# An attention block on one core: output bias moved off TensorE, set-up of the first image reordered

## The edit

The first image's output bias is formed by GpSimd (projection weights times the value bias, broadcast by a DMA) and ScalarE (sum along the free axis), and the 32 narrow matmuls of `out_shift` go. The second hop of the maxima is issued one product earlier on TensorE and ahead of x's block sums on VectorE. `x0_low` runs in the order in which the products use its blocks. In the first image the two rows of t have separate buffers (row 0 in the space of the query and value weights), GpSimd sums both rows before `u_low`, and VectorE's and ScalarE's orders change. In later images the low half of the second row is made in two pieces.

```diff
+        def tc(b, r, i):
+            if apart(b) and r == 0:
+                return w_q[:, i, :]
+            return tmp[:, (3, 4, 5, 10)[i], :]
+        def t_blocks(b, r):
+            return w_q[:, 0:3, :] if apart(b) and r == 0 else tmp[:, 3:6, :]
+        def ts(b, r):
+            return w_v if apart(b) and r == 0 else tmp[:, 6:10, :]
...
@@ sync
+                    sp_eng.wait_ge(b_sq, 3)
+                    sp_eng.dma_start(vec[:, 0, :], qkv_b[2 * C:3 * C].partition_broadcast(P)).then_inc(bv_in, 16)
...
+                        if b[1] == 0 and j == 0 and h == 0:
+                            sp_eng.wait_ge(ob_sum, CT)
...
@@ gpsimd
-                for kind, i in FRONT:
+                for kind, i in (FRONT_0 if b[1] == 0 else FRONT):
...
+                if b[1] == 0:
+                    pool.wait_ge(bv_in, 16)
+                    for t in range(CT):
+                        g.tensor_tensor(w_p[:, t, :], w_p[:, t, :], vec[:, 0, :], ALU.mult).then_inc(ob_prod, 1)
...
@@ scalar
-                for i in range(CT):
-                    out_bias(b, i)
+                if b[1] > 0:
+                    for i in range(CT):
+                        out_bias(b, i)
                 s_first(b, 1)
+                if b[1] == 0:
+                    for t in range(CT):
+                        act.wait_ge(ob_prod, t + 1)
+                        a.activation(w_p[:, t, :], w_p[:, t, :], ACT.Copy, accum_out=obr[:, t:t + 1]).then_inc(ob_sum, 1)
                 exps(b, 0)
...
+                if b[1] == 0:
+                    act.wait_ge(ob_ready, 1)
+                    for i in range(CT):
+                        out_bias(b, i)
                 exps(b, 3)
...
@@ vector
-                for p in range(2):
-                    dve.wait_ge(xhi_done, p + 1)
-                    v.tensor_tensor(xl[:, p, 0:3, :], xf2[:, p, 0:3, :], xh[:, p, 0:3, :], ALU.subtract).then_inc(x0_lo, 1)
-                dve.wait_ge(xhi_done, 4)
-                for s in (4, 5, 3, 6):
-                    v.tensor_tensor(xl[:, :, s, :], xf2[:, :, s, :], xh[:, :, s, :], ALU.subtract).then_inc(x0_lo, 1)
+                for s in (slice(0, 1), slice(4, 5), slice(5, 6), slice(3, 4), slice(1, 3), slice(6, 7)):
+                    dve.wait_ge(xhi_done, 2 if s.start < 3 else 4)
+                    for p in range(2) if s.stop - s.start > 1 else (slice(0, 2),):
+                        ins = v.tensor_tensor(xl[:, p, s, :], xf2[:, p, s, :], xh[:, p, s, :], ALU.subtract)
+                    ins.then_inc(x0_lo, 1)
...
-            x_sums(0)
             dve.wait_ge(am_turned, 1)
             link(v.tensor_reduce(amt[:, :], bank[1][0:3, 0:P], axis=AX.X, op=ALU.max))
             v.tensor_scalar(amd[:, :], ident[0:3, 0:3], amt[:, 0:1], None, ALU.mult).then_inc(am_diag, 1)
+            x_sum_of(0, 0)
...
-            x_sums(1)
+            for k in range(1, 4):
+                x_sum_of(0, k)
+            for k in range(4):
+                x_sum_of(1, k)
             a_low(0)
             x0_low()
...
-                for k in range(3):
-                    t_part(b, 0, k)
                 if first:
                     b_scale()
                     a_low(1)
-                t_part(b, 0, 3)
-                t_part(b, 0, 4)
-                if first:
+                    for k in range(5):
+                        t_part(b, 0, k)
+                    b_low()
+                    for k in range(5):
+                        t_part(b, 1, k)
+                    for k in range(3):
+                        u_part(b, 0, k)
                     t_low(b, 0, 0)
+                else:
+                    for k in range(5):
+                        t_part(b, 0, k)
                     for k in range(3):
-                        t_part(b, 1, k)
-                    b_low()
-                    for k in range(3, 5):
-                        t_part(b, 1, k)
-                    out_shift()
-                for k in range(3):
-                    u_part(b, 0, k)
-                t_low(b, 0, 1 if first else 0)
+                        u_part(b, 0, k)
+                    t_low(b, 0, 0)
...
@@ tensor
-            pe.wait_ge(wpt_read, CT)
             pe.wait_ge(at_read, CT)
             for t in range(CT):
                 for o in range(CT):
-                    if t == 0 and o == 2:
+                    if t == 0:
+                        pe.wait_ge(wpt_read, o + 1)
+                    if t == 0 and o == 1:
                         pe.wait_ge(am_diag, 1)
                         mm(bank[1][:, P:P + 3], ones[0:3, :], amd[:, :], start=True, stop=True).then_inc(am_full, 1)
...
-            def out_shift(half):
-                pe.wait_ge(bm_read, 1)
-                for t in range(2 * half, 2 * half + 2):
-                    for o in range(CT):
-                        ins = mm(ps_vb[:, t:t + 1], w_pt[:, o, t * P:t * P + P], b_v[:, o:o + 1],
-                                 start=(o == 0), stop=(o == CT - 1))
-                ins.then_inc(vo_full, 1)
...
-                        if first:
-                            out_shift(i)
```

More of the change, by code:

```diff
@@ L140, in attention_block_kernel @@
         obias = sb("obias", [P, CT])
+        obr = sb("obr", [P, CT])
         mx = sb("mx", [P, SJ, 2, 2])
@@ L158, in xf @@
             return top[:, NP * p:NP * p + NP, :]
-        et, tf = tmp[:, 0:3, :], tmp[:, 3:11, :]
+        et = tmp[:, 0:3, :]
         def srow(j, h):
@@ L185, in attention_block_kernel, with apart @@
         w_pt = w_k
+        C11, C21, C22, C12 = range(4)
+        S1, S2, S3, S4 = range(4)
+        T_LO = 2 * TR + 1
+        def apart(b):
+            return b[1] == 0
+        def tc(b, r, i):
[6 more added lines that the diff above has]
+            return w_v if apart(b) and r == 0 else tmp[:, 6:10, :]
         bs = mid[:, 0:8 * BW].rearrange("p (k s n) -> p k s n", k=2, n=BW)
@@ L191, in attention_block_kernel @@
         ps_small = pb("ps_small")
-        ps_va, ps_vb, ps_vc = ps_small[:, 16:32], ps_small[:, 32:48], ps_small[:, 48:48 + 6 * CT]
+        ps_va, ps_vc = ps_small[:, 16:32], ps_small[:, 48:48 + 6 * CT]
         vrow_in, vcol_full, vcol_ready = sem("vrow_in"), sem("vcol_full"), sem("vcol_ready")
@@ L203, in attention_block_kernel @@
         at_read, wpt_read, bt_read = sem("at_read"), sem("wpt_read"), sem("bt_read")
-        vec_ready, vec_full, vo_full = sem("vec_ready"), sem("vec_full"), sem("vo_full")
+        vec_ready, vec_full = sem("vec_ready"), sem("vec_full")
+        bv_in, ob_prod, ob_sum, ob_ready = sem("bv_in"), sem("ob_prod"), sem("ob_sum"), sem("ob_ready")
         am_ready, am_full, bm_full = sem("am_ready"), sem("am_full"), sem("bm_full")
@@ L335, in t_sums @@
                 wait(pool, ev["t_dve"], PER["t_dve"], b, 5 * r + 5)
[L336 to L339, removed]
+                if r > 0 and not apart(b):
+                    wait(pool, t_lo, T_LO, b, 2 * r)
+                f = ts(b, r)
+                g.tensor_tensor(f[:, S1, :], tc(b, r, C12), tc(b, r, C22), ALU.add).then_inc(t_sum, 1)
+                g.tensor_tensor(f[:, S3, :], tc(b, r, C11), tc(b, r, C12), ALU.subtract).then_inc(t_sum, 1)
                 wait(pool, t_sum, 4 * TR, b, 4 * r + 1)
-                g.tensor_tensor(tf[:, 4, :], tf[:, 3, :], tf[:, 0, :], ALU.subtract).then_inc(t_sum, 1)
+                g.tensor_tensor(f[:, S2, :], f[:, S1, :], tc(b, r, C11), ALU.subtract).then_inc(t_sum, 1)
                 wait(pool, t_sum, 4 * TR, b, 4 * r + 3)
-                g.tensor_tensor(tf[:, 6, :], tf[:, 1, :], tf[:, 4, :], ALU.subtract).then_inc(t_sum, 1)
+                g.tensor_tensor(f[:, S4, :], tc(b, r, C21), f[:, S2, :], ALU.subtract).then_inc(t_sum, 1)
             def u_low(b, j):
@@ L434, in t_c11 @@
                 wait(act, full["t"], NP * TR, b, NP * r + 5)
-                if r > 0:
+                if r > 0 and not apart(b):
                     wait(act, t_sum, 4 * TR, b, 4 * r - 1)
-                    wait(act, t_lo, 2 * TR, b, 2 * r - 1)
-                a.activation(tf[:, 0, :], bk(b, "t", r, 1)[:, :], ACT.Identity, bias=ta[:, r:r + 1]).then_inc(ev["t_act"], 1)
+                    wait(act, t_lo, T_LO, b, 2 * r - 1)
+                a.activation(tc(b, r, C11), bk(b, "t", r, 1)[:, :], ACT.Identity, bias=ta[:, r:r + 1]).then_inc(ev["t_act"], 1)
             def t_high(b, r, k):
@@ L443, in t_high @@
                     wait(act, ev["t_dve"], PER["t_dve"], b, 5 * r + 4)
-                    a.activation(th[:, r, 0:3, :], tf[:, 0:3, :], ACT.Copy, scale=FT).then_inc(t_hi, 1)
+                    a.activation(th[:, r, 0:3, :], t_blocks(b, r), ACT.Copy, scale=FT).then_inc(t_hi, 1)
                 else:
                     wait(act, t_sum, 4 * TR, b, 4 * r + 4)
-                    a.activation(th[:, r, 3:NP, :], tf[:, 3:NP, :], ACT.Copy, scale=FT).then_inc(t_hi, 1)
+                    a.activation(th[:, r, 3:NP, :], ts(b, r), ACT.Copy, scale=FT).then_inc(t_hi, 1)
             def u_first(b, j):
@@ L562, in one @@
                     b_high()
```

(83 more changed lines are left out.)

## What the kernel has to compute

```python
def _L0_conv_ref(x, gamma, beta, qkv_w, qkv_b, proj_w, proj_b):   # x: 16 x 512 x 32 x 32, fp32
    hn = _group_norm(x, gamma, beta)                               # 32 groups
    qkv = jnp.einsum('bchw,oc->bohw', hn, qkv_w) + qkv_b[None, :, None, None]
    q, k, v = jnp.split(qkv, 3, axis=1)                            # each to (b, 1024, 512)
    attn = jax.nn.softmax(jnp.einsum('bnc,bmc->bnm', q, k) * scale, axis=-1)
    out = jnp.einsum('bnm,bmc->bnc', attn, v)
    out = out.transpose(0, 2, 1).reshape(b, c, h, w)
    out = jnp.einsum('bchw,oc->bohw', out, proj_w) + proj_b[None, :, None, None]
    return x + out
```

## The kernel as it stood

| what | us |
|---|---|
| median of three runs | 1892.45 (1891.75 to 1893.0) |
| profiled execution, its time | 1891.33 |
| profiled execution, span | 1889.5 |
| TensorE busy | 1875.3 |
| VectorE busy | 1239.7 |
| ScalarE busy | 900.1 |
| GpSimd busy | 628.8 |

### Profiler output for the unedited kernel

The page is one execution under the profiler, slowest core; times in us unless marked ns, Lnnn a source line. Parts: engine busy times, 40 slices in busy tenths (PEclk is TensorE's granted clock), DMA queues, the critical chain, the costliest instruction groups (busy, mean ns, idle before and its releaser), DMA issues.

```text
span 1889.5 us, 25717 instructions
## 1 busy us (share of the span) xinstructions
PE 1875.3 (99%) x9995; PEld 984.8 (52%) x9995; DVE 1239.7 (66%) x2397; ACT 900.1 (48%) x1194; POOL 628.8 (33%) x402
## 2 busy tenths in 40 slices
PE   8999999999999999999999999999999999999999
PEld 3644546455464644546455464554646445464554
DVE  7785766757566666765757667575666667657462
ACT  5553544535455353554525445354553535546251
POOL 3613234331343314334132343313433143342320
PEclk9999999999999999999999999999999999999999
DMA  4054250623506135161532606235061351615234
GB/s 178 23 94 130 45 155 25 139 85 64 160 17 157 51 70 154 26 164 34 95 129 45 155 24 144 80 64 160 17 157 51 70 154 27 164 34 94 85 45 111
DMA packets 350841, 173.66 MB, mean 92 GB/s; under 512 B 274920, under 2 KB 340480, under 8 KB 350720
## 3 DMA queue, kind: packets, MB, share of 16 engines
q1 hardware_dynamic: 350672, 172.02, 37.6%
q10 hardware_dynamic: 48, 0.01, 0.0%
HBM read 71.32 MB, written 33.55 MB: 56 GB/s over the span
## 4 chain that ended last, share of the span: by engine, by line
PE 96%; DVE 2%; POOL 0%; ACT 0%; issue 0%; DMA 0%; ACTq 0%; DVEq 0%
PE bank L1036 32%; PE bank L1038 32%; PE bank L1037 32%; PE bank L1178 1%; DVE top L738 0%; DVE st L647 0%; PE bank L1151 0%; POOL tmp L343 0%; DVE bl L935 0%; DMA vrow<-in_L_conv_proj_b 0%; POOL uu L348 0%; DVE bl L939 0%; DVE amx L868 0%; PE ps_small L1132 0%; PE ps_small L1128 0%
## 5 line engine op out<-in xcount | busy, mean ns | idle before, releaser
L1037 PE MATMUL bank<-ptl,uu 128*128 128x512 f16 x1024 | 388.1, 379 | 0.0
L1038 PE MATMUL bank<-pth,uu 128*128 128x512 f16 x1024 | 388.1, 379 | 0.0
L1036 PE MATMUL bank<-pth,uu 128*128 128x512 f16 x1024 | 388.1, 379 | 0.0
L1036 PE MATMUL bank<-xh,top 128*128 128x512 f16 x896 | 339.6, 379 | 1.1 <-DVE top L738 1.1
L1038 PE MATMUL bank<-xh,top 128*128 128x512 f16 x896 | 339.6, 379 | 0.0
L1037 PE MATMUL bank<-xl,top 128*128 128x512 f16 x896 | 339.6, 379 | 0.0
L354 POOL TENSOR_TENSOR top<-top 128x512 f32<-128x512 f32 x30 | 60.8, 2028 | 606.1 <-ACT top L415 606.1
L1036 PE MATMUL bank<-bh,xh 128*128 128x257 f16 x896 | 244.8, 273 | 0.8 <-DVE bl L939 0.7
L1038 PE MATMUL bank<-bh,xl 128*128 128x257 f16 x896 | 244.3, 273 | 0.0
L1037 PE MATMUL bank<-bl,xh 128*128 128x257 f16 x896 | 244.0, 272 | 0.0
L813 DVE SCALAR_TENSOR_TENSOR mid<-tmp,rsc,mid 128x1024 f16<-128x1024 f32 x128 | 179.0, 1408 | 45.5 <-ACT mid L497 45.5
(11 more groups left out here) (178 smaller groups left out, 2763.2 us busy)
## 6 DMA issues: line engine op xcount, KB each, us to landing
ob<-in_x SPq DMA_DIRECT2D x128, 256.0 KB, 3.5
out<-ob SPq DMA_DIRECT2D x128, 256.0 KB, 3.2
xs<-in_x SPq DMA_DIRECT2D x15, 2048.0 KB, 8.9
pth<-in_L_conv_qkv_w SPq DMA_DIRECT2D x8, 256.0 KB, 5.2
xs<-in_x SPq DMA_DIRECT2D x4, 512.0 KB, 7.9
pth<-mid SPq DMA_TRANSPOSE x128, 3.3
ptl<-mid SPq DMA_TRANSPOSE x128, 3.3
ptl<-in_L_conv_proj_w SPq DMA_DIRECT2D x1, 1024.0 KB, 10.7
```

The costliest lines, as they stand in the source:

```text
L1036: mm(dst, wh, mh, start=(start and k == 0), stop=False, skip_group_check=True)
L1037: mm(dst, wh, ml, start=False, stop=False, skip_group_check=True)
L1038: ins = mm(dst, wl, mh, start=False, stop=(stop and k == n - 1), skip_group_check=True)
```

## Expected

TensorE, busy 1875.3 of 1889.5 us, bounds the kernel, with VectorE next in the first image. Sum: 1892.45 less 3.4 (scores earlier) plus 1.2 (late reciprocal), or 1890.2 us, range 1887.6 to 1892.4.

## On the chip

Change in run time: +0.3%.

The changed kernel took 1897.41 us (median of 8 executions, 1894.95 to 1901.15), the kernel before 1891.65 us (8 executions, 1890.73 to 1893.0): 1.003 times as long, 95% interval 1.002 to 1.0039. It is 5.8 us slower, where 2.3 us faster was forecast, and outside the range.

A forecast was written before the change was run, and what follows sets the result against it.

The forecast's parts named there:

- The first t row would start some 4.7 us earlier: First image, TensorE: with narrow bias matmuls, two waits and possibly a half-clock stretch gone, t's first row starts at 41.4 us.
- VectorE is next: First image: VectorE sets the pace; row 0's seventh product waits for the third t_part until 54.1 us, TensorE idling some 4.
- x0_low still ends near 47: First image, VectorE: block sums, a_low and x0_low end near 47 us as before, since only short waits and one slowed subtraction go.
- one slowed subtraction (1.71 against 0.69 us): VectorE, ahead of the t parts: a subtraction taking 1.71 us against 0.69, counted as going away with VectorE's short waits.
- b_low (5.4 us): First image, VectorE after the t_parts end at 56.2 us: b's low halves take 5.4 us, ending at 61.6, ahead of u.
- The half clock: TensorE, first image: 1.5 us at 33 to 36 us goes if the removed waits caused it; new 4 us idle might restore it.
- the slower case: TensorE's new 4 us idle restores half clock, late exponentials delay every score pair: 1896.5 us; slower by over 0.2%, chance 0.05.
- Two groups of narrow bias matmuls, 3.4 us: TensorE, first image: two groups of narrow bias matmuls removed, 3.4 us from start to next start.
- It would come about 1.2 us late: First image: ScalarE's added passes delay the reciprocal, which holds VectorE's parts of score pair 1; its last product waits, 1.2 us late.
- The strongest way to slower: TensorE's new idle time of 4 us restores the half clock and late exponentials hold up every score pair, giving 1896.5 us.

## Looking back

### Why the prediction was wrong

In the first image TensorE makes the products t, then u, then the scores, and u must wait for VectorE. In order, VectorE makes the low halves of x (`x0_low`), scales b and makes the second part of a's low halves, adds row 0 of t in five parts, makes the low halves of b (`b_low`) and adds row 1.

The main cause of the slower kernel is that this chain of VectorE ahead of u, which the forecast rightly took for the bound, became longer than it had been and than was forecast. Two things did that, and each was taken away on the chip. GpSimd now works beside VectorE while it makes the low halves of x and of b: six blocks of x took 9.9 us and b's halves 8.6 us, and with GpSimd held back the same instructions took 6.9 and 4.6 us; the stretch from the first matmul on the bias vectors to the first output tile fell from 107.75 to 103.0 us. It would have fallen further, had GpSimd's sums for b, held back, not then run beside the scaling of b and the halves of a, which cost 2.3 of the 7.0 us. And the scaling of b with the second part of a's low halves now runs ahead of the first t parts; with three t parts put ahead of it again, the stretch took 103.9 us. The kernel before took 101.5 us for it. With both undone it took 99.4 us, and the kernel took 0.9986 times the time of the kernel before (0.9976 to 0.9996) instead of 1.003 times.

Point by point (times of the changed kernel are moved back by the 4.2 us by which its first matmul on the bias vectors started late by chance):

- "The first t row would start some 4.7 us earlier": right. It started 4.87 us earlier. TensorE's wait for the largest magnitudes of a (1.75 us) was gone, and its clock from 33 to 36 us was 1.00 instead of 0.50.
- "VectorE is next", with the seventh product of row 0 waiting for the third t part: right in mechanism. TensorE waited there for 5.7 us, where 4 were forecast.
- "x0_low still ends near 47", the end of x's low halves: this step failed. It ended at 49.9, 2.9 us late. Its rate was read from a trace in which GpSimd was idle while it ran (1.15 us a block); GpSimd's sums for b, started 4 us sooner by the very gain of the first point, now fell on it (1.63 us a block). The forecast had the sign of this in hand: it counted "one slowed subtraction (1.71 against 0.69 us)" of VectorE in the kernel before as going away, and did not ask what had slowed it. GpSimd's sums for a ran beside it.
- "b_low (5.4 us)", b's low halves: this step failed in the same way. It took 8.6 us. The trace before had it partly beside GpSimd; alone it takes 4.6 us, and wholly beside GpSimd 8.6, so that 5.4 was neither bound.
- The half clock was named, but kept out of the sum and put into the slower case. It came back twice, for 9 matmuls behind the wait of 5.7 us and for the last 6 of t behind one of 3.2 us, at 0.43 us a step instead of 0.22: 1.9 and 1.2 us of TensorE's time. 1.3 us of the first held VectorE up, which had to wait 2.25 us for the slow product, and the second lies right ahead of u.
- u was forecast at 65.1 to 66.5 us and came at 74.1. Of the 9.0 us over the lower figure 2.9 are those of x's low halves, 3.1 those of b's, 1.4 VectorE's longer wait for the slow product of row 0, and 1.2 the slow product of row 1. The scores, forecast 3.4 us earlier than in the kernel before, came 4.8 us later.
- "Two groups of narrow bias matmuls, 3.4 us" were booked as removed. Put into the kernel before alone, the bias part left the start of the scores where it was, at 64.89 us, and TensorE's waits for b's low halves grew from 0.67 to 3.1 us. The forecast's sum did not rest on the 3.4 us, since it went by VectorE.
- "It would come about 1.2 us late", of ScalarE's passes ahead of the first exponentials: right, and 0.3 us small. The four score pairs took 38.03 us instead of 36.57, within 0.03 us the same in every kernel with the passes there, and 36.54 with the passes moved behind the exponentials.
- Not forecast: from the first output tile on, the changed kernel is 0.9 us shorter (1763.99 against 1764.87 us). The kernel with the bias part alone does not have this gain (1764.89), so it comes from the rest of the change. The rest alters the later images only where the low half of the second t row is made in two pieces. In the kernel before and in the one with the bias part alone TensorE waits 0.5 us for a low half of t in a later image (at 892 and 895 us), and in no kernel with the two pieces. The other 0.4 us, and whether the two pieces are the reason, were not isolated.

The forecast of 1890.2 us was thus 7.2 us below the measured time. The strongest way to slower that it named, 1896.5 us, came near the time by luck. The half clock in it was real, but it blamed the exponentials for delaying every pair, and they delayed one, and it held nothing of the contention with GpSimd.

The Trainium skill bears on the failed steps: SBUF — State Buffer, Who interferes with whom, says that a VectorE instruction with two inputs in SBUF contends with a GpSimd instruction that reads SBUF, and that one of them waits for the other instead of sharing. Both slowed instructions have two such inputs. The t parts, which read one from a PSUM bank, took 0.7 us beside GpSimd too (in the kernel before, from 61.5 to 63.8 us). In sum the trace nearly agrees: b's halves and GpSimd's four sums need 4.4 and 5.1 us alone, 9.5 together, and side by side they took 8.5 us from the first start to the last end. Seen instruction by instruction, both engines' durations grew (VectorE's 0.69 to 1.37 us, GpSimd's 1.27 to 1.7 us), so the profile shows no single one as the one that waits.

### What to carry to other kernels

A duration in a trace belongs to its neighbours in time: before a wait is taken away, ask which engine's work moves forward by it and what it will run beside, and take the rate of an instruction with and without that company as two bounds. Work taken off a busy engine is worth nothing where another engine's chain sets the next start; add up that other chain first, and put nothing ahead of the link that the busy engine waits for. An instruction that a trace shows slower than its twin is a sign that such company is already at work. Where a wait of several us is forecast for TensorE, give the half clock behind it a price in the sum and a chance: in these kernels it came behind waits of 2.2, 2.5, 3.1, 3.2, 5.7 and 7.3 us, and not behind one of 2.4 and one of 3.6 us.

### What was not expected of the hardware

Two small instructions of VectorE in the set-up took 1.18 and 1.19 us in the changed kernel and 0.23 us each in the kernel before, though nothing there had changed. VectorE's timeline, then GpSimd's, of the changed kernel:

```profile
12.79 1.18 DVE L907 TENSOR_SCALAR gamx<-vcol,sc 128x4 f32<-128x4 f32 x1
14.00 1.19 DVE L908 TENSOR_SCALAR betx<-vcol,sc 128x4 f32<-128x4 f32 x1
```

```profile
12.68 2.48 POOL L396 TENSOR_TENSOR vec<-vec,tmp 128x512 f32<-128x512 f32 x2 [1.82 <-ACT tmp L542]
```

GpSimd's two additions end near 13.9 and at 15.16 us, and the small instructions end with them, at 13.97 and 15.19. In the kernel before the additions began at 13.57 us, after both small ones (11.68 and 11.95): the weights had come 0.9 us later, and VectorE was there 1.1 us sooner. So about 1 us in when either engine gets there decides whether VectorE loses 2 us, and with it goes how long TensorE waits for the mean (0.7 us in the kernel before, 2.5 in the changed one). Over the eight traces, the first matmul on the bias vectors starts at 23.0 and 23.2 us where neither small instruction was stretched, at 24.0 us in both where only the second was, and at 24.8 to 27.4 us in the four where both were. It looks like the contention of the main cause, met by chance; no run took it away here. Together with the clock behind the wait it would account for much of the 4 to 6 us between single times of one kernel:

```profile
21.00:24.00 3.00, 3.00 (x6) 1.45 (x7) 0.65 (x4) 0.00 (x0) 0.00 (x0) 0.50 0.00 0
```

But a wait does not bring the half clock each time. Here 2.5 us did. In the kernel with both the order and the overlap undone TensorE waited 2.4 us at this place, and its clock stayed at 1.00 from 21 to 24 us; the first matmul on the bias vectors then started at 24.76 us instead of 27.36. With the first t parts put back alone, a wait of 3.6 us later on was followed by the full clock, and one of 2.2 us by the half clock. What decides between the two was not tried.
